# Two GNN layers on one core: gathers paced by the look-ups of TensorE, and four key blocks of 25 tiles in place of eight

**Profile.** How to read it: one execution, slowest core, us unless ns; L and a number is a source line. 1 busy time by engine, 2 the same in 40 slices (tenths; PEclk the granted TensorE clock), 3 DMA queues, 4 the chain that set the end, 5 groups by cost and what they waited for, 6 DMA issues and landing times.

```text
span 10505.9 us, 112976 instructions
## 1 busy us (share of the span) xinstructions
PE 4838.7 (46%) x42173; PEld 3805.2 (36%) x42173; DVE 3442.0 (33%) x7996; ACT 3487.1 (33%) x4281; POOL 5028.8 (48%) x5301
## 2 busy tenths in 40 slices
PE   2444444444444444444434455445554455544554
PEld 0143333333333333333323444334443344433443
DVE  2343333333333333333422333223332233322333
ACT  2432333332233333233323333333333333333333
POOL 5535544445554444555354444444444444444444
PEclk6566666666666666666656677666666666666665
DMA  4500111011011011101110111011110111101111
GB/s 148 198 17 21 22 22 22 18 22 22 20 22 22 18 22 22 22 20 22 29 33 8 10 10 10 8 10 10 10 10 8 10 10 10 10 8 10 10 10 11
DMA packets 663670, 248.36 MB, mean 24 GB/s; under 512 B 539840, under 2 KB 636985, under 8 KB 662966
## 3 DMA queue, kind: packets, MB, share of 16 engines
q0 software_dynamic: 169440, 48.05, 4.9%
q10 hardware_dynamic: 421870, 84.39, 4.5%
q1 hardware_dynamic: 72296, 115.06, 3.2%
HBM read 81.76 MB, written 164.99 MB: 23 GB/s over the span
## 4 chain that ended last, share of the span: by engine, by line
issue 42%; PE 37%; another core or an unknown queue 12%; ACT 5%; DVE 2%; DMA 1%; ACTq 0%; SPq 0%; POOL 0%; DVEq 0%; POOLq 0%
PE ps_table L690 30%; PE ps_table L700 4%; ACT hot_key L874 4%; PE ps_misc L666 2%; DMA relation_table<-scanned 1%; ACT hot_key L879 0%; ACT hot_type L875 0%; DVE scanned L1157 0%; PE ps_table L810 0%; PE ps_table L778 0%; ACT scanned L846 0%; ACTq L830 0%; PE ps_misc L765 0%; DVE source L1198 0%
## 5 line engine op out<-in xcount | busy, mean ns | idle before, releaser
L690 PE MATMUL ps_table<-node_parts,hot_key 128*128 128x192 bf16 (+1 forms) x34944 | 3957.3, 262 | 4750.8 <-issue 4739.8
L690 PEld LDWEIGHTS ps_table<-node_parts,hot_key 128*128 128x128 bf16 x34944 | 3132.8, 102 | 5449.7 <-issue 5393.4
L874 ACT ACTIVATE hot_key<-ps_misc,less_key 128x512 bf16<-128x512 f16 x2912 | 1722.1, 702 | 6482.0 <-PE ps_misc L666 3523.1
L518 POOL DMA_INDIRECT rows<-relation_table,idx x2496 | 2390.4, 958 | 2407.2 <-DVE scanned L1157 1652.0
L518 POOL DMA_INDIRECT rows<-type_table,idx x2392 | 2256.9, 944 | 2611.2 <-DVE scanned L1157 1865.8
L1193 DVE TENSOR_TENSOR picked<-ps_table,hot_tile 128x416 f32<-128x416 f32 x728 | 422.2, 580 | 5511.2 <-remote 2925.4
L879 ACT ACTIVATE hot_key<-hot_key,ones 128x3072 bf16<-128x3072 bf16 (+1 forms) x364 | 1172.6, 3221 | 11.8
L1198 DVE TENSOR_REDUCE source<-picked 128x32 f32<-128x416 f32 x728 | 625.9, 860 | 24.9
L1207 DVE TENSOR_REDUCE rows<-by_in 128x32 f32<-128x512 f32 (+1 forms) x780 | 547.9, 702 | 26.7
L1202 DVE TENSOR_TENSOR by_in<-ps_table,source 128x512 f32<-128x512 f32 (+1 forms) x728 | 513.7, 706 | 25.1
L1157 DVE TENSOR_TENSOR_SCAN scanned<-cont,scanned,rows 128x62 f32<-128x62 f32 x1664 | 419.0, 326 | 2.0
(11 more groups left out here) (207 smaller groups left out, 1863.2 us busy)
## 6 DMA issues: line engine op xcount, KB each, us to landing
scanned<-scanned ACTq DMA_DIRECT2D x52, 992.0 KB
rows<-relation_table,idx POOLq DMA_INDIRECT x2496
rows<-type_table,idx POOLq DMA_INDIRECT x2392
relation_table<-scanned SPq DMA_DIRECT2D x50, 765.0 KB
relation_table<-t_buf SPq DMA_DIRECT2D x48, 765.0 KB
scanned<-scanned ACTq DMA_DIRECT2D x52, 496.0 KB
he<-in_edge_attr SPq DMA_DIRECT2D x52, 434.0 KB
type_table<-t_buf SPq DMA_DIRECT2D x14, 448.0 KB
```

Of the source, the lines that this page charges most:

```text
L518: pool.indirect_dma_start(out=rows[:, k, :], out_offset=None, in_=table, in_offset=bass.IndirectOffsetOnAxis(ap=index[:, k:k + 1], axis=0) ...
L690: pe.matmul(ps_table[duo][:, 0, t * BLOCK_W:t * BLOCK_W + width], hot_key[:, b, g, edges], node_parts[:, part, g:TILES:BLOCKS, :], start=( ...
L874: act.activation(hot_key[:, b, g, :], match_bank[:, 0, :], ACT.Abs, bias=less_key[:, g:g + 1])
```

**Timings so far.**

| | us |
|---|---|
| median of 3 runs | 10561.96 (10559.03 to 10563.94) |
| profiled execution, first to last instruction | 10505.9 |
| PE busy | 4838.7 (46%), 42173 matmuls |
| PEld busy | 3805.2 (36%) |
| DVE busy | 3442.0 (33%) |
| ACT busy | 3487.1 (33%) |
| POOL busy | 5028.8 (48%) |
| mean granted clock of PE | 0.663 |

**Computes.**

```python
# layer 0: 90 relation types
h_src = h[src]
e   = concat([h_src @ Ws.T, he @ Ws.T, h[dst] @ Ws.T]) @ Wa.T     # one score per edge
msg = einsum('ei,eio->eo', h_src, W_rel[rel_type]) * e
x   = layernorm(x + segment_sum(msg, dst, 12500))
# layer 1: 8 edge types
msg = einsum('emh,eh->em', edge_emb[edge_type].reshape(-1, 16, 16), x[src])
m   = segment_sum(msg, dst, 12500)
x   = layernorm(x + GRU(m, x))
```

**Modification.** Three things change together.

- **Gathers are paced.** Each looked-up column's last product adds one to a new semaphore, `looked_up`. Gather k of chunk m waits until `columns_before(k)` columns of that chunk are looked up: the share k / own of them, rounded up, and LEAD = 2 more, at most all. So the first gather of a chunk waits for its second column, then one to three gathers go with each column, and the last eight of layer 0 (36 to 43) wait for all 16.
- **Five quads, four blocks.** QUADS goes from (4, 4) to (5, 5): layer 0 gathers 44 columns and looks up 16, layer 1 gathers 42 and looks up 20. BLOCKS goes from 8 to 4, of 25 tiles each (the tiles padded to 100), so that a column takes 12 pairs, 400 wide, and has a PSUM bank of its own; 25 candidates are left, and DVE's mask and sum go over 800 elements a duo in place of 416, with features outside and candidates inside. All one-hots are made by ACT (four Abs of keys in place of eight); `rest_one_hot` is gone.
- **Scores.** The relations' matrices lose their 17th column (L700's products are 256 wide), and the source's part of the score of the looked-up columns is made once a chunk by DVE in `score_rows`. Flags (`cont`), scores and `he_w` move from SBUF to a free PSUM bank. The scans are spread over five quads.

The diff, cut to its core:

```diff
-QUADS = (4, 4)
+QUADS = (5, 5)
+LEAD = 2
...
+        self.looked_up = (self.quads - self.known) * QUAD
+
+    def columns_before(self, k):
+
+        return min(self.looked_up, -(-k * self.looked_up // self.own) + LEAD)
...
-    BLOCKS = 8
+    BLOCKS = 4
     BLOCK_TILES = -(-TILES // BLOCKS)
     BLOCK_W = BLOCK_TILES * D
+    PADDED = BLOCKS * BLOCK_TILES
...
-        node_parts = sb("node_parts", [P, 3, TILES + 2, D], BF16)
+        node_parts = sb("node_parts", [P, 3, BLOCKS, D, BLOCK_TILES], BF16)
...
+        cont = ps_hist[:, 0:CHUNK]
+        score = ps_hist[:, CHUNK:2 * CHUNK]
+        he_w_ps = ps_hist[:, 2 * P:2 * P + D]
...
-            def gather(rows, table, index, width, landed):
+            def gather(rows, table, index, width, landed, before=lambda k: None):
                 pool.sem_inc(gather_begun, 1)
                 for k in range(width):
+                    before(k)
                     pool.indirect_dma_start(out=rows[:, k, :], out_offset=None, in_=table,
...
+            def beside_look_ups(lay, m):
+
+                def wait(k):
+                    if k == 0 or lay.columns_before(k) > lay.columns_before(k - 1):
+                        pool.wait_ge(looked_up[lay.n], m * lay.looked_up + lay.columns_before(k))
+                        pool.sem_inc(gather_begun, 1)
+
+                return wait
...
-                            width = len(range(g, TILES, BLOCKS)) * D
                             for part in range(3):
-                                pe.matmul(ps_table[duo][:, 0, t * BLOCK_W:t * BLOCK_W + width], hot_key[:, b, g, edges],
-                                          node_parts[:, part, g:TILES:BLOCKS, :],
-                                          start=(g == 0 and part == 0), stop=(g == BLOCKS - 1 and part == 2))
+                                last = pe.matmul(ps_table[duo][:, t, 0:BLOCK_W], hot_key[:, b, g, edges],
+                                                 node_parts[:, part, g, :, :].rearrange("p f j -> p (f j)"),
+                                                 start=(g == 0 and part == 0), stop=(g == BLOCKS - 1 and part == 2))
+                        last.then_inc(looked_up[lay.n], 1)
...
-                        last = pe.matmul(ps_table[duo][:, 1 + t, 0:lay.outs * D], hot[:, edges],
+                        last = pe.matmul(ps_table[duo][:, DUO, t * D * D:(t + 1) * D * D], hot[:, edges],
...
+            def score_rows(lay, m, half):
+
+                own, first = lay.share, DUO * lay.known
+                dve.tensor_tensor(src_dot[:, 0:first, :], known[:, bass.ds(m * DUO, DUO), :],
+                                  src_w[:, :].unsqueeze(1).to_broadcast([P, first, D]), ALU.mult)
+                dve.tensor_tensor(src_dot[:, first:own, :], source[:, first:own, :],
+                                  src_w[:, :].unsqueeze(1).to_broadcast([P, own - first, D]), ALU.mult
+                                  ).then_inc(score_step, 1)
+                dve.wait_ge(score_step, m + 1)
+                dve.tensor_reduce(rows0[:, half, lay.own:CHUNK, D], src_dot[:, 0:own, :], AX, ALU.add
+                                  ).then_inc(rows_scored, 1)
...
-            SCAN_WITH = (range(0), range(8), range(8, 20), range(20, 2 * D))
+            SCAN_WITH = (range(0), range(8), range(8, 16), range(16, 24), range(24, 2 * D))
```

More of the change, by code:

```diff
@@ L351, in build @@
         layers = [
-            Layer(0, BLOCKS, KNOWN[0], t90_sb, RELS, RELS,
-                  [rel_mats[:, k, :, :].rearrange("r o i -> r (o i)") for k in range(3)], RD, rows0),
-            Layer(1, BLOCKS - 2, KNOWN[1], t8_sb, TYPES, 3 * STRIP, [type_mats[:, :]], D, rows1),
+            Layer(0, KNOWN[0], t90_sb, RELS, RELS,
+                  [rel_mats[:, k, :, :].rearrange("r o i -> r (o i)") for k in range(3)], rows0),
+            Layer(1, KNOWN[1], t8_sb, TYPES, 3 * STRIP, [type_mats[:, :]], rows1),
         ]
@@ L584, in pair @@
                         pool.wait_ge(t1_out[half], 16 * (GROUPS // 2))
-                    gather(rows1[:, h, :, :], table1, idx[:, h, :], layers[1].own, rows1_in[h])
+                    gather(rows1[:, h, :, :], table1, idx[:, h, :], layers[1].own, rows1_in[h],
+                           beside_look_ups(layers[1], i * 2 + h))
             pair(0)
@@ L999, in split_nodes @@
             def split_nodes(nodes):
-                return split(nodes, whole[:, 0:TILES * D].rearrange("p (t f) -> p t f", f=D),
-                             [node_parts[:, k, 0:TILES, :] for k in range(3)])
+                return split(nodes.rearrange("p (j g) f -> p j g f", g=BLOCKS),
+                             whole[:, 0:PADDED * D].rearrange("p (j g f) -> p j g f", g=BLOCKS, f=D),
+                             [node_parts[:, k, :, :, :].rearrange("p g f j -> p j g f") for k in range(3)])
             dve.wait_ge(weights_in, WEIGHTS_IN)
@@ L1099, in _ @@
             hold(0)
-            pair(0)
-            with dve.Fori(1, PICKS - 1) as i:
-                pair(i)
-            pair(PICKS - 1, True)
+            pair(0, 0, 1)
+            with dve.Fori(1, BLOCK_TILES - 1) as j:
+                for of_four in range(2):
+                    pair(j * 2 + (of_four - 1), j, of_four)
+            pair(PICKS - 2, BLOCK_TILES - 1, 0)
+            pair(PICKS - 1, BLOCK_TILES - 1, 1, True)
             dve.wait_ge(rel_parts_set, 1)
             split(rel_rows[:, :, :].rearrange("r i o -> r o i"),
-                  whole[0:RELS, 0:RD * D].rearrange("r (o i) -> r o i", i=D),
+                  whole[0:RELS, 0:D * D].rearrange("r (o i) -> r o i", i=D),
                   [rel_mats[:, k, :, :] for k in range(3)]).then_inc(product_mats_set[0], 1)
@@ L1228, in chunk_rows @@
                         base = base + 1
-                    if q + 1 < lay.quads or not last:
-                        rest_one_hot(lay, m * lay.quads + (q + 1), lay.half(parity, q + 1))
                     make_rows(lay, m, parity, q, base, between)
```

125 lines of the change are left out of this document (60 added, 65 removed).

**Effect.** Faster: a run takes 26.7% less time than it did.

The changed kernel takes 7741.13 us in the median of 4 runs (7736.03 to 7754.61) where the kernel before, beside it, takes 10560.49 us: a ratio of 0.733, 95% interval 0.731 to 0.735. The forecast was 8770 us with a range of 8000 to 9980: faster, as forecast, but by 27% where 17% were forecast, and outside the range.

The account below looks back on a forecast made before the run. Gathers, each leaving 1.405 us of work that holds up PE, were taken as the bound. Gathers' work plus standstills gave chunks of 77.2 and 74.0 us: 10505.9 − 1830 + 34, plus 56 for the median, 8770 us; range 8000 to 9980.

Parts of the forecast that it names:

- The reading of the crawl: PE beside gathers: each gather leaves 1.405 us of work in something PE's instructions need; PE lives on some 63 stored pairs.
- Rival 3: Gathers don't cause PE's crawl, or the gate doesn't act: +3.9 us a chunk, about 11,000 us; chance 4%.
- The gathers' term: Each chunk takes 1.405 us for every gather: 61.8 us for 44 in layer 0, 59.0 us for 42 in layer 1.
- the price of a standstill: Each time PE's 63 pairs run out, one awaited column comes on top: 3.47 us in layer 0, 15.0 us a layer-1 chunk.
- Rival 1: PE's store refills only partly in gaps between gathers; slower below 31 or 27 pairs, up to about 10,980 us; chance 13%.
- Rival 2: PE falls to half clock throughout: 9730 us; shares 22% with a partly filled store that is still faster.
- the milder form of this rival: Only the columns POOL awaits run at half clock: 82.1 and 78.8 us a chunk, 9270 us; no separate chance.
- The covers: DVE's added work (at most 49 and 50 us a chunk) and ACT's 30 us stay hidden within the chunk, adding nothing.
- the sum's 34: Rest of the change: 2 × 12 us at the layers' ends and at most 10 us for strided splits, together +34 us.

Follow-up runs that it names:

- `no_gate`: The changed kernel with the gate alone taken away, so a chunk's gathers go out back to back: 10623.32 us, ratio 1.006.
- `extra_pairs`: The changed kernel with six more pairs of weight load and matmul, 16 wide, ahead of each looked-up column: 7866.09 us, ratio 0.745.
- `narrow_parts`: The changed kernel with the second and third bf16 part looked up for one feature of 16 only, same number of pairs: 7602.22 us, ratio 0.720.
- `fine`: The changed kernel with the gate counting quarter columns (every third product), the lead still two columns: 7685.16 us, ratio 0.731.

**Why the prediction was right in its direction and wrong in its size.**

**The reading of the crawl held.** PE does 59 to 64 pairs at pace beside gathers, whatever their width (63 in 5 us before, 62 in 9.8 us after, 64 in 10 us in `no_gate`, 59 and 60 in 6.8 and 6.6 us in `extra_pairs` and `narrow_parts`), and then only crawls until 1.405 us for each gather have passed: 61.95 us after the start for 44 gathers in `no_gate`, 15.7 us for 11 in the changed kernel. What it is that gathers and PE share, no run shows. Rival 3 is out: with the gate alone the time falls by 19%, and POOL waits for PE 310 times by name and 335 times for a releaser that the profile doesn't name; in the pause shown that one is PE's late increment.

**The gathers' term held.** 61.8 and 59.0 us a chunk are the larger part of 68.8 and 63.8, and the forecasts for 48, 40 and 38 gathers made with it (and with the measured 7.0 and 4.8 us, scaled by pairs) were off by 1.4% at most in either layer with four blocks.

**The step that failed is the price of a standstill.** The sum had 4.44 and 4.76 of them a chunk, at 3.47 and 3.15 us: 15.4 and 15.0 us. Measured are 7.0 and 4.8. Pauses of POOL above 0.15 us beyond its usual gap of 0.30 are 5.2 and 5.8 a chunk (counted over the two layers from the gathers' starts), so the number was if anything too low, and the price came to 1.35 and 0.83 us. What was wrong is the wait itself: by the prediction PE "gets instructions again, does the awaited column, and POOL starts anew". Inside a chunk the awaited column was done before the pause began, in 413 of 429 pauses; POOL waited for its increment, which in the pause shown came 0.25 us after the gathers' work, and needed 0.80 us more to its next gather. That is 0.94 and 0.79 us a pause in the mean, not 3.47 and 3.15. Only before the first two gathers of layer 0's chunks did POOL often wait for a column that PE still had to make; there the pauses add 3.8 us a chunk (0.9 in layer 1). The clock was forecast too low as well, 0.66 where the windows have 0.81 and 0.91, but that is not what made the price small. Of the pauses inside layer 0's chunks 63 stood at 0.50 throughout and 59 at 1.00, and beyond the gathers' work they cost 1.06 and 0.98 us (medians).

**The range was too narrow for a reason that stood in the working.** Its lower end took a whole column at full clock for each standstill, less one standstill a chunk. No row kept that term from being nothing: 61.8 and 59.0 us a chunk, 10505.9 − 52 × (92.7 − 61.8 + 93.7 − 59.0) + 34 + 56 = 7185 us. A price with no row of its own should have been bounded by zero.

**Rival 1**, the store that fills only partly, is out: PE gets its 62 pairs from a pause of 3.07 us. The pauses of `fine`, shorter by a fifth, came a fifth more often; whether a shorter one brings fewer pairs is not shown. **Rival 2**, half clock throughout, is out with 0.81 and 0.91. The Trainium skill, "TensorE: Matmul & The Clock Gate", Part 1, has it that an idle stretch brings the lower level back. The trace agrees in the pause shown: PE stood still from 2583.13 to 2585.97 and restarts at 0.50, which it keeps to 2592.00; from there to 2600.53 it has 0.97. So the milder form of this rival, the awaited columns at half clock, is borne out where there is such a column, at 2561.24; its price of 82.1 and 78.8 us did not come, since the other standstills have none.

**The covers held.** DVE needed 1517.28 / 2500 = 61% of layer 0, 41.5 us a chunk (at most 49 was forecast), with 986 ns for the mask and 986 for the sum (forecast 1.11 us, and 1.07 to 1.65). Scans that read their flags from PSUM take 325 ns. ACT is at 38%. Outside the chunks the time grew by 28 us, near the sum's 34 but at another place: the first gather of layer 0 starts at 421.8 us instead of 393.7, since it waits for two columns (396.3 in `no_gate`), and the two layers' ends together added nothing.

**What to carry to other kernels.**

When two engines that don't wait for each other run slow beside each other, look for what they share, and count from the start of a disturbance to its end: it gave 1.405 us a gather here, which no busy time shows. Work that disturbs another engine can be handed out in small portions tied to the other's progress; only then did fewer instructions and fewer gathers pay here. Before a wait is priced by the work that it waits for, look when that work ended: here the work was done and its semaphore increment came late. Bound a price that no row shows by zero.

**What the runs showed of the hardware that I had not expected.**

- TensorE's undisturbed stretch beside gathers is 59 to 64 pairs of weight load and matmul, in the five places shown: 63 in 5.0 us at 196 columns on average, 62 in 9.8 us at 400.
- TensorE's semaphore increments come late beside gathers: in the pause shown 9.5 us after the product that they belong to, 0.25 us after the end of the gathers' work.
- A pause of 3 us in the gathers, 1 us of it beyond the work of those already issued, was enough for the next 62 pairs.
- The gathers' 1.405 us held with 11 in a row (15.68 us, 1.43 each), with 44, 46 and 48.
- A longer lead of the columns cost 14% (LEAD 8, 0.839 against 0.733), a shorter one gained 0.7% (0.681 against 0.686 with six quads and the finer gate).
